# Two steps of the layer norm on VectorE written as sums along the free axis, in a two-layer graph attention kernel

## The chip, the cores and the metric

The kernel runs on one core of one Trainium2 chip. The metric is the device time of one execution in microseconds (us), as the median of several executions. The engines of a core are called as in the profile: PE is TensorE, which multiplies matrices and transposes (PEld is its loading of weights, which goes on beside the multiplications), DVE is VectorE, ACT is ScalarE, POOL is GpSimd and SP is SyncE, which issues most DMAs.

## The reference

Sixteen graphs ("batches") of 512 nodes with 256 features go through two layers. Layer 0 is an attention with 8 heads under an adjacency mask, layer 1 a graph attention with one head. After each layer the input is added and each row of 256 features is normalised:

```python
def _layernorm(x, axis=-1, eps=1e-05):
    m = jnp.mean(x, axis=axis, keepdims=True)
    v = jnp.var(x, axis=axis, keepdims=True)
    return (x - m) / jnp.sqrt(v + eps)
...
x = _layernorm(x + _L0_gnn_ref(x, adj, Wq, bq, Wk, bk, Wv, bv, Wo, bo), axis=-1)
x = _layernorm(x + _L1_gnn_ref(x, adj, W, a), axis=-1)
```

## The kernel before

A batch's 512 rows lie as T = 4 tiles of 128 rows, one row a partition. The attention of layer 0 is cut into U = 16 units of a batch: a unit u is one head and one half of the 512 query rows, that is two tiles s = 0 and 1 of 128 queries by 512 keys. Every engine has its own written-out order, a loop over the units, and the engines meet by semaphores alone. A unit goes through this chain: PE writes its scores into one of two PSUM banks (L376, one bank for each s); DVE adds the mask and takes the row's minimum (L898, `mask`, which gives `probs` and `row_min`); ACT takes the exponential (L688); DVE takes the reciprocal of the sum (L904, `rden`); POOL multiplies with it (L1210, `normalize`); PE transposes the result (L383); ACT (L695, L699) or DVE (L910) copies the transposes to SBUF as `pt`; PE multiplies them with the values (L399). The stages run ahead of each other: while PE transposes unit u, it writes the scores of unit u + 4, DVE masks u + 3, ACT takes the exponential of u + 3 and POOL normalises u + 1. The scores of a unit wait until DVE has masked the unit before in the same bank (semaphore `masked`).

Everything else hangs beside these units, at a place (u, step) that a table for each engine names (`dve_place`, `pool_place`, `act_place`, `pe_place`). In one pass of the loop there are the units of batch b, the projections of batch b + 1, layer 1 and the first norm of batch b - 1 and the second norm of batch b - 2. What the text below names of it:

- The first norm works on `y` (after layer 0), the second on `z` (after layer 1), each in halves of two tiles. DVE takes statistics of a row (`bn_stats`, L931 and L983) and puts them together to mean and variance (`bn_aggr`, L936 and L988) in `moments` and `moments2`, two numbers for each tile and row. Then `deviation_ready` adds epsilon to the variance in place (L925) and writes the negated mean (L926), each for two tiles, so 128 partitions by 2 elements. POOL takes the power -0.5 (L1215) and applies both (L1225 first norm, L1234 second norm).
- `deviation_ready` stands four times in a pass: `aggr0` at (15, 4), `aggr1` at (4, 0), `left_aggr0` at (5, 0) and `left_aggr1` at (6, 0). In the pass that the rows below show, from 423.6 to 474.5 us, these are the places at 427.3, 439.1, 442.3 and 446.4 us.
- Around (5, 0): POOL has `normalize` of unit 5 and then `add_bo` (L1252, x plus a bias, 128x512) in its order, PE transposes `x1` (L416) and multiplies layer 1's `h` (L424), ACT copies `h` to SBUF (L734 and L735), and PE then broadcasts one of its columns (L430).
- After the last batch `last_layer1` works tile by tile without units beside it; there `last_tile` does the two steps for one element a partition (L1074, L1076).

Of the kernel before, what the change touches and what calls it, by code (L numbers as in the profile page):

```python
# [20 lines left out]
F32R = mybir.dt.float32r  # L21
I32 = mybir.dt.int32
ALU = mybir.AluOpType
ACT = mybir.ActivationFunctionType

P = 128
EPS = 1e-5
# [5 lines left out]
def gat_kernel(nc, x, adj, Wq, bq, Wk, bk, Wv, bv, Wo, bo, W1, a1, out):  # L33
# [4 lines left out]
    T = N // P  # L38
# [18 lines left out]
    with ExitStack() as ctx:  # L57
        def sb(name, shape, dt=F32):
            return ctx.enter_context(nc.sbuf_tensor(name, shape, dt))
# [19 lines left out]
        neg_half = sb("neg_half", [P, T])  # L79
# [21 lines left out]

        y = sb("y", [P, T, D])
        stats = sb("stats", [P, T, 6])
        moments = sb("moments", [P, T, 2])

        neg_mean = sb("neg_mean", [P, 2, T])
        rstd = sb("rstd", [P, 2, T])
        x1 = sb("x1", [P, T, D])
        x1t = sb("x1t", [P, C, N])

# [7 lines left out]
        p1t = sb("p1t", [P, T, N])  # L118
        z = sb("z", [P, T, D])
        stats2 = sb("stats2", [P, T, 6])  # L120
        moments2 = sb("moments2", [P, T, 2])

        w_in = edge[:, :, :].rearrange("p a b -> p (a b)").rearrange("p (m c i) -> p m c i", m=4, c=C)
# [64 lines left out]
        moments_done = sem("moments_done")  # L189
        moments_ready = sem("moments_ready")  # L190
        rstd_done = sem("rstd_done")
# [27 lines left out]
        moments2_done = sem("moments2_done")  # L219
        moments2_ready = sem("moments2_ready")  # L220
        rstd2_done = sem("rstd2_done")
# [449 lines left out]
        def _(act):  # L671
# [30 lines left out]
            def edge_power(c, kt):  # L702

                wait(act, shift_added, 4 * c + kt + 1)
                nc.scalar.activation(edge[:, kt, :], edge[:, kt, :], ACT.Exp, bias=h[:, kt, 4:5]).then_inc(p1_done, 1)

# [168 lines left out]
        def _(dve):  # L875
            def x_low(a, c, bank):
                wait(dve, xt_hi_done, 2 * a + c + 1)
                nc.vector.tensor_tensor(xt_lo[:, c, :], bank[:, :], xt_hi[:, c, :].bitcast(F32), ALU.subtract  # L878
                                        ).then_inc(xt_lo_done, 1)

            def qk_low(a, n, lo, hi, tile, bias, bank):
                wait(dve, qk_hi_done, 4 * a + n + 1)
                nc.vector.scalar_tensor_tensor(lo[:, tile, :], bank[:, :], bias[:, tile:tile + 1],
                                               hi[:, tile, :].bitcast(F32), ALU.add, ALU.subtract
                                               ).then_inc(qk_lo_done, 1)

            def v_add(a, half, bank):
# [3 lines left out]
                                        bank[:, :].rearrange("p (t d) -> p t d", t=2),  # L891
                                        bias_v[:, None, :].broadcast_to([P, 2, D]), ALU.add).then_inc(v_new_done, 1)

            def mask(g, u, s):
# [3 lines left out]
                nc.vector.tensor_tensor_reduce(probs[:, u % RING, s, :], s_bank[:, s, :],  # L898
                                               mask0[:, 2 * place(u)[1] + s, :], 1.0, TOP, ALU.add, ALU.min,
                                               row_min[:, u % RING, s:s + 1]).then_inc(masked, 1)  # L900
# [11 lines left out]
            def residual(b, half):  # L912
# [5 lines left out]
                nc.vector.tensor_tensor(y[:, rows, :], m0[:, :].rearrange("p (t d) -> p t d", t=2),  # L918
                                        x_bo[:, rows, :], ALU.add).then_inc(y_done, 1)

            def deviation_ready(norm, moms, half, aggregated, before, done):

                rows = slice(2 * half, 2 * half + 2)
                wait_apart(dve, dve_passed, aggregated, before + 2 * half + 2)
                nc.vector.tensor_scalar(moms[:, rows, 1], moms[:, rows, 1], EPS, None, ALU.add).then_inc(done, 1)  # L925
                nc.vector.tensor_scalar(neg_mean[:, norm, rows], moms[:, rows, 0], -1.0, None, ALU.mult).then_inc(done, 1)  # L926

            def row_stats(b, half):
                wait(dve, y_done, 2 * b + half + 1)
# [3 lines left out]
            def row_moments(b, half):  # L933
                for t in (2 * half, 2 * half + 1):
                    wait_apart(dve, dve_passed, stats_done, 4 * b + t + 1)
                    nc.vector.bn_aggr(moments[:, t, :], stats[:, t, :]).then_inc(moments_done, 1)  # L936
                deviation_ready(0, moments, half, moments_done, 4 * b, moments_ready)

            def edge_mask(c, t):
# [45 lines left out]
            def left_moments(c, half):  # L985
                for t in (2 * half, 2 * half + 1):
                    wait_apart(dve, dve_passed, stats2_done, 4 * c + t + 1)
                    nc.vector.bn_aggr(moments2[:, t, :], stats2[:, t, :]).then_inc(moments2_done, 1)  # L988
                deviation_ready(1, moments2, half, moments2_done, 4 * c, moments2_ready)

# [11 lines left out]
            dve.wait_ge(s_qk_bias, 16 * 2)  # L1003
            nc.vector.tensor_scalar(bias_q[:, :], bias_q[:, :], -SCALE, None, ALU.mult).then_inc(consts_done, 1)
            nc.vector.memset(neg_half[:, :], -0.5).then_inc(consts_done, 1)
            dve.wait_ge(consts_done, 1)
            qk_low(0, 0, q_lo, q_hi, 0, bias_q, m0)
            qk_low(0, 1, k_lo, k_hi, 0, bias_k, m1)
# [51 lines left out]
            def last_tile(c, t):  # L1060
                wait(dve, p1_done, 4 * c + t + 1)
                nc.vector.reciprocal(rden1[:, t:t + 1], den1[:, t:t + 1]).then_inc(rden1_done, 1)
                wait(dve, pv1_done, 2 * c + t + 1)
                wait(dve, rden1_done, 2 * c + t + 1)
                wait(dve, z_right_done, c + 1)
                nc.vector.scalar_tensor_tensor(z[:, t, 0:O1], tail_z[t], rden1[:, t:t + 1], x1[:, t, 0:O1],  # L1066
                                               ALU.mult, ALU.add).then_inc(z_left_done, 1)
                wait(dve, z_left_done, 4 * c + t + 1)
                nc.vector.bn_stats(stats2[:, t, :], z[:, t, :]).then_inc(stats2_done, 1)  # L1069
                wait_apart(dve, dve_passed, stats2_done, 4 * c + t + 1)  # L1070
                nc.vector.bn_aggr(moments2[:, t, :], stats2[:, t, :]).then_inc(moments2_done, 1)  # L1071
                wait_apart(dve, dve_passed, moments2_done, 4 * c + t + 1)
                tile = slice(t, t + 1)
                nc.vector.tensor_scalar(moments2[:, tile, 1], moments2[:, tile, 1], EPS, None, ALU.add  # L1074
                                        ).then_inc(moments2_ready, 1)
                nc.vector.tensor_scalar(neg_mean[:, 1, tile], moments2[:, tile, 0], -1.0, None, ALU.mult  # L1076
                                        ).then_inc(moments2_ready, 1)

            def last_layer1(c):
# [108 lines left out]
        def _(pool):  # L1188
# [21 lines left out]
                    nc.gpsimd.tensor_scalar(p, p, rden[:, u % RING, s:s + 1], 1.0, ALU.mult, ALU.mult  # L1210
                                            ).then_inc(normed, 1)

            def inverse_deviation(norm, moms, rows, done):

                nc.gpsimd.tensor_tensor(rstd[:, norm, rows], moms[:, rows, 1], neg_half[:, rows], ALU.pow  # L1215
                                        ).then_inc(done, 1)

            def first_norm(c, half):
                rows = slice(2 * half, 2 * half + 2)
                wait_apart(pool, pool_passed, moments_ready, 4 * c + 2 * half + 2)  # L1220
                inverse_deviation(0, moments, rows, rstd_done)
                wait(pool, z_left_done, 4 * c - 2 + 2 * half)
                wait_apart(pool, pool_passed, rstd_done, 2 * c + half + 1)
                for t in (2 * half, 2 * half + 1):
                    nc.gpsimd.tensor_scalar(x1[:, t, :], y[:, t, :], neg_mean[:, 0, t:t + 1], rstd[:, 0, t:t + 1],  # L1225
                                            ALU.add, ALU.mult).then_inc(x1_done, 1)

            def second_norm(c, half):
                rows = slice(2 * half, 2 * half + 2)
                wait_apart(pool, pool_passed, moments2_ready, 4 * c + 2 * half + 2)  # L1230
                inverse_deviation(1, moments2, rows, rstd2_done)
                wait_apart(pool, pool_passed, rstd2_done, 2 * c + half + 1)
                for t in (2 * half, 2 * half + 1):
                    nc.gpsimd.tensor_scalar(z[:, t, :], z[:, t, :], neg_mean[:, 1, t:t + 1], rstd[:, 1, t:t + 1],  # L1234
                                            ALU.add, ALU.mult).then_inc(z_normed, 1)
# [31 lines left out]
            def last_layer1(c):  # L1267

                first_norm(c, 0)
                first_norm(c, 1)  # L1270
                second_norm(c - 1, 0)
                second_norm(c - 1, 1)
                right_output(c)
                for t in range(T):
                    tile = slice(t, t + 1)
                    wait_apart(pool, pool_passed, moments2_ready, 4 * c + 2 * t + 2)
                    inverse_deviation(1, moments2, tile, rstd2_done)
                    wait_apart(pool, pool_passed, rstd2_done, 2 * c + t + 1)
                    nc.gpsimd.tensor_scalar(z[:, t, :], z[:, t, :], neg_mean[:, 1, tile], rstd[:, 1, tile],
                                            ALU.add, ALU.mult).then_inc(z_normed, 1)  # L1280
# [70 lines left out]
```

## Time and profile before

| | us |
|---|---|
| median of 3 runs (lowest to highest) | 864.32 (862.85 to 864.92) |
| the profiled execution | 864.09 |
| its span, first to last instruction | 862.3 |
| PE busy in the span | 835.3 (97%) |
| DVE busy | 744.8 (86%) |
| ACT busy | 719.2 (83%) |
| POOL busy | 618.4 (72%) |

Busy is the time in which at least one instruction of the engine is recorded as running. An instruction that waits for something inside the engine counts as busy too, so a long duration can hold a wait. The clock granted to TensorE is 0.995 of its full 2.4 GHz over the span. A pass of the loop takes 50.87 us.

### The profile page before, as it was taken

How to read it: one execution, taken by the hardware profiler on the slowest of the kernel's cores; microseconds unless marked ns; L12 is line 12 of the kernel's file. 1: busy time of each engine (PE TensorE's matmuls, PEld its weight loads, DVE VectorE, ACT ScalarE, POOL GpSimd, SP SyncE). 2: the span in 40 equal slices, each digit the busy share in tenths (PEclk: the TensorE clock that was granted, in tenths of full speed). 3: DMA queues.
4: the chain of work that ended last, by engine and by line, in shares of the span. 5: the costliest groups of instructions: out<-in, count | busy, mean ns of one | idle time of the engine just before them, and what ended most of it. 6: DMA issues, size and time to landing. Idle time of an engine off the chain costs nothing. (4 is left out here: it accounts for less than half of the span.)

```text
span 862.3 us, 25071 instructions
## 1 busy us (share of the span) xinstructions
PE 835.3 (97%) x6916; PEld 685.9 (80%) x6916; DVE 744.8 (86%) x2304; ACT 719.2 (83%) x1732; POOL 618.4 (72%) x860
## 2 busy tenths in 40 slices
PE   7899999999999999999999999999999999999976
PEld 5577888887878888787888888888788888878665
DVE  4978889889898999989989998999989898998955
ACT  3898898988888888888988888798888889888833
POOL 2646577776877868776886877777687777768853
PEclk9999999999999999999999999999999999999998
DMA  6413142332414233241423324232332423323001
GB/s 203 115 47 97 53 102 63 94 91 70 100 58 101 60 98 86 73 102 56 103 67 91 79 79 100 64 94 76 82 88 70 103 63 95 83 76 96 27 1 49
DMA packets 56575, 70.16 MB, mean 81 GB/s; under 512 B 13536, under 2 KB 31584, under 8 KB 56544
## 3 DMA queue, kind: packets, MB, share of 16 engines
q1 hardware_dynamic: 55904, 68.73, 30.1%
q0 software_dynamic: 256, 0.52, 0.2%
q10 hardware_dynamic: 384, 0.52, 0.2%
q8 instruction: 15, 0.25, 0.1%
q14 instruction: 16, 0.13, 0.1%
HBM read 11.01 MB, written 8.39 MB: 22 GB/s over the span
## 5 line engine op out<-in xcount | busy, mean ns | idle before, releaser
L1210 POOL TENSOR_SCALAR probs<-probs,rden 128x512 f32<-128x512 f32 x512 | 347.3, 690 | 184.7 <-DVE rden L904 182.2
L688 ACT ACTIVATE probs<-probs,row_min 128x512 f32<-128x512 f32 x512 | 375.3, 735 | 18.9 <-DVE row_min L898 18.9
L898 DVE CUSTOM_DVE_ANT_0 probs<-s_bank,mask 128x512 f32<-128x512 f32 x512 | 337.1, 682 | 32.2 <-PE s_bank L376 30.4
L383 PE MATMUL pt_bank<-ident,probs 128*128 128x128 f32 x2048 | 270.3, 273 | 4.8 <-DVE pt L910 1.4
L383 PEld LDWEIGHTS pt_bank<-ident,probs 128*128 128x128 f32 x2048 | 236.9, 141 | 41.6 <-POOL probs L1210 8.1
L376 PE MATMUL s_bank<-k_stack,q_stack 96*128 96x512 f32 x512 | 201.2, 452 | 3.8 <-DMA k_stack<-k_lo 1.7
L695 ACT COPY pt<-pt_bank 128x512 f32<-128x512 f32 x256 | 150.9, 590 | 25.6 <-PE pt_bank L383 24.8
L399 PE MATMUL o_bank<-pt,v_cur 128*32 128x256 f32 x2048 | 123.8, 382 | 0.8 <-ACT pt L695 0.8
L376 PEld LDWEIGHTS s_bank<-k_stack,q_stack 96*128 96x128 f32 x512 | 88.4, 189 | 32.1 <-DVE row_min L898 11.3
L688 ACT ACTIVATION_READ_ACCUMULATOR probs<-probs,row_min 128x1 f32 x512 | 104.1, 203 | 0.0
L399 PEld LDWEIGHTS o_bank<-pt,v_cur 128*32 128x32 f32 x2048 | 60.2, 109 | 44.4 <-issue 10.6
L910 DVE COPY pt<-pt_bank 128x512 f32<-128x512 f32 x128 | 87.6, 685 | 2.1 <-PE pt_bank L383 1.8
L1241 POOL TENSOR_TENSOR edge<-edge,shift_rows 128x512 f32<-128x512 f32 x60 | 76.1, 1288 | 0.7
L699 ACT COPY pt<-pt_bank 128x512 f32<-128x512 f32 x128 | 74.3, 580 | 0.0
L408 PE MATMUL m<-wo,ot 128*128 128x256 f32 x256 | 63.3, 380 | 0.7 <-ACT ot L721 0.7
L458 PE MATMUL m<-h,edge 128*128 128x129 f32 x480 | 58.3, 275 | 0.0
L458 PEld LDWEIGHTS m<-h,edge 128*128 128x128 f32 x480 | 57.1, 192 | 0.7
L1215 POOL TENSOR_TENSOR rstd<-moments,neg_half 128x2 f32<-128x2 f32 (+1 forms) x66 | 45.6, 691 | 15.5 <-DVE neg_mean L926 8.3
L349 PE MATMUL m<-xt_hi,qkv_hi 128*128 128x512 f32 x128 | 54.5, 426 | 0.5 <-DVE xt_lo L878 0.5
L350 PE MATMUL m<-xt_lo,qkv_hi 128*128 128x512 f32 x128 | 51.6, 403 | 0.0
L351 PE MATMUL m<-xt_hi,qkv_lo 128*128 128x512 f32 x128 | 51.2, 400 | 0.0
L408 PEld LDWEIGHTS m<-wo,ot 128*128 128x128 f32 x256 | 46.1, 190 | 6.1 <-ACT ot L721 1.2
(115 smaller groups left out, 1258.2 us busy)
## 6 DMA issues: line engine op xcount, KB each, us to landing
q_stack<-q_hi SPq DMA_DIRECT2D x252, 64.0 KB, 2.0
k_stack<-k_hi SPq DMA_DIRECT2D x248, 64.0 KB, 2.0
x_in<-in_x_dram SPq DMA_DIRECT2D x16, 512.0 KB, 3.6
q_stack<-q_lo SPq DMA_DIRECT2D x128, 64.0 KB, 2.0
k_stack<-k_lo SPq DMA_DIRECT2D x124, 64.0 KB, 2.0
out_dram<-z SPq DMA_DIRECT2D x15, 512.0 KB, 3.0
probs<-in_adj_dram SPq DMA_DIRECT2D x1, 1024.0 KB, 7.0
out_dram<-z SPq DMA_DIRECT2D x4, 128.0 KB, 1.7
```

What stands on the lines that cost most here:

```text
L376: nc.tensor.matmul(s_bank[:, s, :], q_stack[:, head, q_tile], k_stack[:, head, :], start=True, stop=True).then_inc(scores_done, 1)
L383: mm = nc.tensor.transpose(pt_bank[:, s, kt, :], probs[:, u % RING, s, kt * P:(kt + 1) * P], ident[:, :])
L399: mm = nc.tensor.matmul(o_bank[j * DH:(j + 1) * DH, 0:HALF], v_cur[:, kt, head * DH:(head + 1) * DH], pt[:, G * (quad % 2) + j, kt, :], st ...
L408: mm = nc.tensor.matmul(m0[:, i * D:(i + 1) * D], ot[:, c, rows], wo[:, c, :], start=(c == 0), stop=(c == C - 1))
L458: mm = nc.tensor.matmul(bank[:, i * (O1 + 1):(i + 1) * (O1 + 1)], edge[:, kt, (2 * half + i) * P:(2 * half + i + 1) * P], h[:, kt, F:F + O ...
L688: nc.scalar.activation(p, p, ACT.Exp, bias=row_min[:, u % RING, s:s + 1], scale=-1.0, accum_out=den[:, u % RING, s:s + 1]).then_inc(exp_do ...
L695: nc.scalar.copy(pt[:, u % (2 * G), :, 0:P], pt_bank[:, 0, :, :]).then_inc(pt0_done, 1)
L699: nc.scalar.copy(pt[:, u % (2 * G), :, P:HALF], pt_bank[:, 1, :, :]).then_inc(pt1_done, 1)
L898: nc.vector.tensor_tensor_reduce(probs[:, u % RING, s, :], s_bank[:, s, :], mask0[:, 2 * place(u)[1] + s, :], 1.0, TOP, ALU.add, ALU.min, ...
L910: nc.vector.tensor_copy(pt[:, u % (2 * G), :, P:HALF], pt_bank[:, 1, :, :]).then_inc(pt1_done, 1)
L1210: nc.gpsimd.tensor_scalar(p, p, rden[:, u % RING, s:s + 1], 1.0, ALU.mult, ALU.mult).then_inc(normed, 1)
L1241: nc.gpsimd.tensor_tensor(edge[:, kt, :], edge[:, kt, :], shift_rows[:, :], ALU.add).then_inc(shift_added, 1)
```

## The change

`moments` and `moments2` get a third column that holds epsilon, set once near the start by two memsets. Instead of adding a constant in place, DVE sums the variance and that column along the free axis (`tensor_reduce`, add) into a tile of its own, `variance`. Instead of a multiplication by -1, it sums the mean, one element long, with the negated output. POOL's power reads `variance`. Counts and places of the instructions are the same, apart from the two memsets. The same replacement is made in `last_tile`.

```diff
-        moments = sb("moments", [P, T, 2])
+        moments = sb("moments", [P, T, 3])
...
+        variance = sb("variance", [P, 2, T])
...
-                nc.vector.tensor_scalar(moms[:, rows, 1], moms[:, rows, 1], EPS, None, ALU.add).then_inc(done, 1)
-                nc.vector.tensor_scalar(neg_mean[:, norm, rows], moms[:, rows, 0], -1.0, None, ALU.mult).then_inc(done, 1)
+                nc.vector.tensor_reduce(variance[:, norm, rows], moms[:, rows, 1:3], AXIS.X, ALU.add).then_inc(done, 1)
+                nc.vector.tensor_reduce(neg_mean[:, norm, rows], moms[:, rows, 0:1], AXIS.X, ALU.add, negate=True
+                                        ).then_inc(done, 1)
...
-                    nc.vector.bn_aggr(moments[:, t, :], stats[:, t, :]).then_inc(moments_done, 1)
+                    nc.vector.bn_aggr(moments[:, t, 0:2], stats[:, t, :]).then_inc(moments_done, 1)
...
             nc.vector.memset(neg_half[:, :], -0.5).then_inc(consts_done, 1)
+            nc.vector.memset(moments[:, :, 2], EPS)
+            nc.vector.memset(moments2[:, :, 2], EPS)
             dve.wait_ge(consts_done, 1)
...
-                nc.gpsimd.tensor_tensor(rstd[:, norm, rows], moms[:, rows, 1], neg_half[:, rows], ALU.pow
+                nc.gpsimd.tensor_tensor(rstd[:, norm, rows], variance[:, norm, rows], neg_half[:, rows], ALU.pow
```

DVE's order at (5, 0) of the loop, before the change: the last copy of unit 4, `left_aggr0` (L988, L925, L926), `left_stats1` (L983) and the reciprocal for unit 6:

```order
L910 COPY pt<-pt_bank 128x4x128
L988 BN_AGGR moments<-stats 128x2 x2
L925 TENSOR_SCALAR moments<-moments 128x2
L926 TENSOR_SCALAR neg_mean<-moments 128x2
L231 REGISTER_ALU
L983 BN_STATS stats<-z 128x6 x2
L904 RECIPROCAL rden<-den 128x2
```

The same place with the change:

```order
L912 COPY pt<-pt_bank 128x4x128
L991 BN_AGGR moments<-stats 128x2 x2
L927 TENSOR_REDUCE variance<-moments 128x2
L928 TENSOR_REDUCE neg_mean<-moments 128x2
L233 REGISTER_ALU
L986 BN_STATS stats<-z 128x6 x2
L906 RECIPROCAL rden<-den 128x2
```

No instruction has moved; two have another operation, and the first of them another output. The other lines have new numbers alone.

## Rows read from the trace of the kernel before

**Rows 1.** Stretches (us), busy of each engine (instructions), granted clock, DMA share, GB/s

```profile
423.60:474.50 50.90, 50.79 (x430) 42.07 (x429) 45.96 (x143) 44.28 (x108) 38.53 (x54) 1.00 0.32 83
...
447.00:453.00 6.00, 5.89 (x52) 4.68 (x53) 5.21 (x17) 6.00 (x16) 5.78 (x10) 1.00 0.06 20
```

**Rows 2.** DVE by line: busy us, mean ns, idle before

```profile
L925 DVE TENSOR_SCALAR moments<-moments 128x2 f32<-128x2 f32 x62 | 30.2, 487 | 9.2
L926 DVE TENSOR_SCALAR neg_mean<-moments 128x2 f32<-128x2 f32 x62 | 26.5, 427 | 0.0
```

**Rows 3.** Two single lines: duration ns as min/median/max, first and last start

```profile
L926 DVE TENSOR_SCALAR neg_mean<-moments x62: 155/163/1349, 73.3 to 839.4; 128x2 f32<-128x2 f32 x62
...
L904 DVE RECIPROCAL rden<-den x256: 141/156/168, 24.0 to 821.4; 128x2 f32<-128x2 f32 x128
```

**Rows 4.** DVE in order of time around (5, 0): start us, us taken

```profile
441.90 0.24 DVE L988 BATCH_NORM_AGGREGATE moments<-stats 128x2 f32<-128x6 f32 x2
442.29 0.64 DVE L925 TENSOR_SCALAR moments<-moments 128x2 f32<-128x2 f32 x1
442.83 1.34 DVE L926 TENSOR_SCALAR neg_mean<-moments 128x2 f32<-128x2 f32 x1
...
444.81 0.66 DVE L898 CUSTOM_DVE_ANT_0 probs<-s_bank,mask 128x512 f32<-128x512 f32 x1
...
446.40 0.17 DVE L925 TENSOR_SCALAR moments<-moments 128x2 f32<-128x2 f32 x1
...
446.87 0.69 DVE L898 CUSTOM_DVE_ANT_0 probs<-s_bank,mask 128x512 f32<-128x512 f32 x1 [0.16 <-PE s_bank L376]
```

**Rows 5.** POOL in order of time, the same stretch

```profile
441.54 1.36 POOL L1210 TENSOR_SCALAR probs<-probs,rden 128x512 f32<-128x512 f32 x2
442.86 1.28 POOL L1252 TENSOR_TENSOR x_bo<-x_in,bias_o 128x512 f32<-128x512 f32 x1
...
446.91 1.36 POOL L1210 TENSOR_SCALAR probs<-probs,rden 128x512 f32<-128x512 f32 x2 [0.46 <-DVE rden L904]
...
450.21 2.70 POOL L1210 TENSOR_SCALAR probs<-probs,rden 128x512 f32<-128x512 f32 x4
```

**Rows 6.** ACT in order of time, the same stretch

```profile
445.52 0.72 ACT L688 ACTIVATE probs<-probs,row_min 128x512 f32<-128x512 f32 x1 [0.44 <-DVE row_min L898]
...
447.42 0.47 ACT L734 COPY h<-m 128x402 f32<-128x402 f32 x1
...
451.04 0.59 ACT L699 COPY pt<-pt_bank 128x512 f32<-128x512 f32 x1
```

**Rows 7.** PE in order of time, the same stretch

```profile
443.02 0.71 PE L376 MATMUL s_bank<-k_stack,q_stack 96*128 96x512 f32 x2
...
447.62 0.49 PE L376 MATMUL s_bank<-k_stack,q_stack 96*128 96x512 f32 x1
448.12 0.65 PE L430 MATMUL m<-ident,h 128*128 128x128 f32 x4
448.53 0.48 PE L376 MATMUL s_bank<-k_stack,q_stack 96*128 96x512 f32 x1
448.85 1.04 PE L383 MATMUL pt_bank<-ident,probs 128*128 128x128 f32 x8
...
451.07 1.33 PE L383 MATMUL pt_bank<-ident,probs 128*128 128x128 f32 x8
```

**Rows 8.** Waits over the whole span: us in total, times, longest us

```profile
PEld m L430 <- ACT h L735: 4.4, 14, 0.3
```

**Rows 9.** DVE in order of time, at (15, 4) and after it

```profile
427.30 0.97 DVE L925 TENSOR_SCALAR moments<-moments 128x2 f32<-128x2 f32 x1
...
431.99 0.17 DVE L973 RECIPROCAL rden<-m 128x2 f32<-128x2 f32 x1 [0.50 <-PE m L458]
```

**Rows 10.** DVE in order of time, at the start and after the last unit

```profile
12.44 0.75 DVE L883 SCALAR_TENSOR_TENSOR q_lo<-m,bias_q,q_hi 128x512 fp32r<-128x512 f32 x1 [2.98 <-ACT q_hi L682]
...
832.96 0.17 DVE L973 RECIPROCAL rden<-m 128x2 f32<-128x2 f32 x1 [4.79 <-PE m L458]
```

More of the change, by code:

```diff
@@ L23 @@
 ALU = mybir.AluOpType
+AXIS = mybir.AxisListType
 ACT = mybir.ActivationFunctionType
@@ L120, in gat_kernel @@
         stats2 = sb("stats2", [P, T, 6])
-        moments2 = sb("moments2", [P, T, 2])
+        moments2 = sb("moments2", [P, T, 3])
         w_in = edge[:, :, :].rearrange("p a b -> p (a b)").rearrange("p (m c i) -> p m c i", m=4, c=C)
@@ L987, in left_moments @@
                     wait_apart(dve, dve_passed, stats2_done, 4 * c + t + 1)
-                    nc.vector.bn_aggr(moments2[:, t, :], stats2[:, t, :]).then_inc(moments2_done, 1)
+                    nc.vector.bn_aggr(moments2[:, t, 0:2], stats2[:, t, :]).then_inc(moments2_done, 1)
                 deviation_ready(1, moments2, half, moments2_done, 4 * c, moments2_ready)
@@ L1070, in last_tile @@
                 wait_apart(dve, dve_passed, stats2_done, 4 * c + t + 1)
-                nc.vector.bn_aggr(moments2[:, t, :], stats2[:, t, :]).then_inc(moments2_done, 1)
+                nc.vector.bn_aggr(moments2[:, t, 0:2], stats2[:, t, :]).then_inc(moments2_done, 1)
                 wait_apart(dve, dve_passed, moments2_done, 4 * c + t + 1)
                 tile = slice(t, t + 1)
-                nc.vector.tensor_scalar(moments2[:, tile, 1], moments2[:, tile, 1], EPS, None, ALU.add
+                nc.vector.tensor_reduce(variance[:, 1, tile], moments2[:, tile, 1:3], AXIS.X, ALU.add
                                         ).then_inc(moments2_ready, 1)
-                nc.vector.tensor_scalar(neg_mean[:, 1, tile], moments2[:, tile, 0], -1.0, None, ALU.mult
+                nc.vector.tensor_reduce(neg_mean[:, 1, tile], moments2[:, tile, 0:1], AXIS.X, ALU.add, negate=True
                                         ).then_inc(moments2_ready, 1)
@@ L1211, in normalize, with inverse_deviation @@
                                             ).then_inc(normed, 1)
-            def inverse_deviation(norm, moms, rows, done):
-                nc.gpsimd.tensor_tensor(rstd[:, norm, rows], moms[:, rows, 1], neg_half[:, rows], ALU.pow
+            def inverse_deviation(norm, rows, done):
+                nc.gpsimd.tensor_tensor(rstd[:, norm, rows], variance[:, norm, rows], neg_half[:, rows], ALU.pow
                                         ).then_inc(done, 1)
@@ L1220, in first_norm @@
                 wait_apart(pool, pool_passed, moments_ready, 4 * c + 2 * half + 2)
-                inverse_deviation(0, moments, rows, rstd_done)
+                inverse_deviation(0, rows, rstd_done)
                 wait(pool, z_left_done, 4 * c - 2 + 2 * half)
@@ L1230, in second_norm @@
                 wait_apart(pool, pool_passed, moments2_ready, 4 * c + 2 * half + 2)
-                inverse_deviation(1, moments2, rows, rstd2_done)
+                inverse_deviation(1, rows, rstd2_done)
                 wait_apart(pool, pool_passed, rstd2_done, 2 * c + half + 1)
@@ L1276, in last_layer1 @@
                     wait_apart(pool, pool_passed, moments2_ready, 4 * c + 2 * t + 2)
-                    inverse_deviation(1, moments2, tile, rstd2_done)
+                    inverse_deviation(1, tile, rstd2_done)
                     wait_apart(pool, pool_passed, rstd2_done, 2 * c + t + 1)
```

## The prediction

> **What bounds the kernel now.** The stretches come first. In one pass of the loop PE is recorded as busy for 50.79 of 50.90 us, at full clock, DVE for 45.96, ACT for 44.28, POOL for 38.53 [rows 1]. So 14 passes run at PE's pace, and microseconds saved on DVE count only where PE waits for something that hangs on DVE. A matmul's duration can hide a wait, so I then read PE in order of time, looking for the same instructions standing further apart at one place than at another.
>
> The lines of DVE come second, because the two replaced instructions stand out there. For two elements a partition they take 487 and 427 ns on average, while the reciprocal, also two elements, never takes more than 168 [rows 2, 3]. L926 itself has a median of 163 and a longest of 1349 ns [rows 3]: usually it is as cheap as the reciprocal, and sometimes it waits inside.
>
> The order of time around (5, 0) shows for what. L925 starts at 442.29 and ends at 442.93; POOL's two normalisations from 441.54 end at 442.90. L926 follows and ends at 444.17; POOL's `add_bo`, started at 442.86, ends at 444.14 [rows 4, 5]. Twice this `tensor_scalar` finishes just behind the POOL instruction that was running when it began. Just before, two L988, which also read and write SBUF, got through in 0.24 us beside the same normalisations [rows 4]. So it is this operation that waits for POOL, not any small DVE instruction.
>
> The third view is the path from there to PE. After the late L926 come statistics, a reciprocal and the mask of unit 8, L898 at 444.81 [rows 4]. ACT had been idle 0.44 us for it when its exponential started at 445.52 [rows 6]. From there ACT has no idle row until the last copy of unit 7 at 451.04, and in 447 to 453 it is busy 6.00 of 6.00 us [rows 1, 6]. PE meets this chain twice:
>
> - L430 needs ACT's copies of `h`, which begin at 447.42 only [rows 6]. It starts 0.50 us after the scores at 447.62; after the scores at 448.53 the next matmul starts 0.32 us later [rows 7]. So 0.18 us are lost. PEld's wait for this copy occurs 14 times over the span [rows 8], once a pass.
> - The eight transposes from 451.07 take 1.33 us, the eight from 448.85 take 1.04 [rows 7]. The second four need ACT's copy from 451.04, which ends at 451.63 [rows 6], and POOL's second multiplication of the four from 450.21, a chain that began at 446.91 after 0.46 us of waiting for DVE's reciprocal [rows 5]. So 0.29 us are lost.
>
> **The change, part by part.** *What one sum costs.* No `tensor_reduce` is in the trace. Its nearest rows are the reciprocal (141 to 168 ns, same shape and sides) [rows 3] and, as the upper end, the L925 it replaces with its waits (487) [rows 2]. I take 0.16 us, because it reads one SBUF operand as the reciprocal and L988 do, and those run through beside POOL. Per pass two pairs wait now: L925 at (15, 4) with 0.97 us [rows 9], and the pair at (5, 0) with 0.64 and 1.34 [rows 4]. Busy time of DVE should fall by 62 x (487 + 427 - 2 x 160) ns = 36.8 us. The question is what of it PE sees.
>
> A rule speaks against this replacement: the Trainium skill, "VectorE: DVE Perf Modes", section "Rules for kernel authors", says of `tensor_reduce` on a hot path to expect one element a cycle and calls it the slowest DVE op. For two to four elements the rate hardly matters: with the roughly 150 fixed cycles of the same page's section "Side-by-side: where the cycles go for N=2048 bf16" and its 0.96 GHz, my estimate from that page is (150 + 4) / 0.96 = 160 ns, so the sum is the same by the page as by the rows. The other page that bears on it, "SBUF — State Buffer", section "Who interferes with whom", says that `tensor_scalar` can take the port pair shared with GpSimd, whole or not at all, and that `tensor_reduce` on trn2 never does. With the first half the trace agrees (L926's 1.34 us behind `add_bo`); of the second no row here shows anything.
>
> *The pair at (5, 0).* It ends 444.17 - 442.29 = 1.88 us after its start; two sums in 0.32 end 1.56 earlier. The mask at 444.81 could then start at 443.25 but needs PE's scores from 443.02, which last to 443.73 for both banks and thus to about 443.5 for the first [rows 7]: about 1.2 us earlier. That is more than ACT's 0.44 idle, so ACT goes on without it and its chain comes 0.44 us earlier. `h` is copied by 0.44 earlier, more than the 0.18 PE lost; the copy for the transposes ends at 451.63 - 0.44 = 451.19, and PE, 0.18 earlier itself, wants it at 451.07 + 0.44 - 0.18 = 451.33. POOL's normalisations from 446.91 start up to 1 us earlier. Both waits go: 0.18 + 0.29 = 0.47 us a pass, x 14 = 6.6 us.
>
> *What is late next.* The mask of unit 9 at 446.87 waits for PE's own scores, 0.16 us [rows 4]; it stays. Later in the pass I found every long DVE and ACT chain begun by an idle that ends with PE, so they come earlier with it.
>
> *The pair at (15, 4).* L925's 0.97 us fall to 0.16: 0.8 us of DVE. Nothing of it reaches PE: DVE then catches up and stands idle 0.50 us at 431.99 for PE's sums of layer 1 [rows 9]. If that cover went, up to 0.8 - 0.5 = 0.3 us a pass would count; I take 0.
>
> *The two undisturbed pairs* (446.40, L925 at 0.17 [rows 4], and the one at (4, 0) like it): 0.17 against 0.16, so 0. *The memsets* stand in front of an idle of 2.98 us in which DVE waits for ACT's first projection [rows 10]: 0. *After the last unit* DVE stands idle for 4.79 us behind the first pair [rows 10], and `last_tile` exchanges single-element instructions for others of the same kind: 0, with a few hundredths either way. *POOL* reads a tile of its own in place of every second element of `moments`: 0.
>
> The sum against the profiled execution: 864.09 - 6.6 = 857.5 us. That execution lies 0.2 us under the median of the runs, well inside their spread; I leave it at that.
>
> **The rivals.**
>
> *Half of it.* Of the two PE waits only one goes, because another chain ends just behind. For it speaks that the second wait has two enders, ACT's copy and POOL's multiplication, a few hundredths apart; against it that both hang on the same late DVE. Left would be 14 x 0.18 = 2.5 or 14 x 0.29 = 4.1 us: 861.6 or 860.0.
>
> *No change, as PE does not see it.* ACT's work would be held by PE and not by DVE. For it speaks that PE is busy nearly without a gap [rows 1]; against it ACT's named idle for `row_min` [rows 6] and the 14 waits for `h` [rows 8]. 864.
>
> *No change, as the sums wait too.* If the sums waited for POOL like the instructions that they replace, all would stay at 864. Against it: L988 and L904 never do [rows 3, 4].
>
> *Slower: the sum itself is long.* Let one take x us. At (5, 0) the pair saves 1.88 - 2x; at (6, 0) the pair, now about 0.24 to its end, costs 2x - 0.24 more, and the mask behind it has 0.16 to spare [rows 4]. So from 4x = 1.88 + 0.24 + 0.16, x = 0.57, that mask is late, and PE's scores at 447.62 begin when it ends. From there each 0.1 us costs 0.4 us a pass; at x = 0.69 the loss equals the gain of 0.47. At x = 0.8 it is 0.92 us a pass, and of the gain only 0.28 is left: 14 x 0.64 = 9 us, 873. The page's word of the slowest DVE op would speak for this; against it is that no DVE row with a handful of elements goes above 0.18 us unless it waits for POOL.
>
> **How the numbers follow.** Both waits gone: 0.70. Half: 0.12. No change, by either road: 0.13. Slower: 0.05. A difference under 0.3%, 2.6 us, can hardly be told from none here. Nearly all of the first two cases is beyond it: faster 0.80, same 0.15, slower 0.05. The likeliest time is 857.5 us. Its own range is 855.5 (the 0.3 us a pass from (15, 4) counted in half) to 859.5 (a third of the gain met by waits that now lie just behind). For eight in ten I go from 855.0 up to 862.0, which takes in the half gain and leaves out no change and slower.
>
> **What would show it.** In the changed kernel's profile every execution of the two sums at 0.14 to 0.2 us, the longest too; DVE's busy time down by some 37 us; no ACT idle before the exponential of the mask at (5, 0); L430 about 0.32 us after the scores before it; the transposes of unit 8 at 1.04 us; a pass of 50.4 instead of 50.87 us. The prediction is wrong in its first step if a sum takes as long as POOL's instruction beside it. It is wrong in its second if the sums are short and a pass is still 50.87 us long, and then the row that ends PE's wait at `h` or at unit 8 says what was overlooked.

## The result, and the profile after

| | before | after |
|---|---|---|
| median of the runs, us (lowest to highest) | 863.59 (861.55 to 864.92, 4 runs) | 854.46 (853.27 to 855.78, 4 runs) |
| ratio after to before, 95% interval | | 0.9897 [0.9870, 0.9923] |
| profiled execution, and its span | 864.09, 862.3 | 853.9, 852.1 |
| start to the first score (L376, now L378) | 19.83 | 17.99 |
| a pass, mean over ten | 50.867 | 50.320 |
| first score to last score | 796.62 | 789.08 |
| last score to the end | 45.83 | 45.03 |

The change makes the kernel 1.03% faster. The median lies 0.5 us under the lower edge of the range given, 855.0, and 3.0 us under the forecast of 857.5. A pass is here the distance from a score of one batch to the same score of the next. It became 0.547 us shorter, where 0.47 was forecast. The stretch between the first and the last score became 7.54 us shorter; the rest of the profile's 10.2 us lies at the start (1.84) and in the tail (0.80).

The two sums, one line each: engine, operation, count, shortest, median and longest duration in ns, first and last start.

```profile
L927 DVE TENSOR_REDUCE variance<-moments x62: 156/158/160, 71.2 to 829.8; 128x2 f32<-128x4 f32 x62
...
L928 DVE TENSOR_REDUCE neg_mean<-moments x62: 144/145/148, 71.2 to 829.8; 128x2 f32<-128x2 f32 x62
```

The longest of 62 is 160 and 148 ns; the same two steps took up to 1.34 us in one place before [rows 3, 4]. Summed over their executions they take 18.8 us instead of the 56.7 of [rows 2]. The Trainium skill, "SBUF — State Buffer", section "Who interferes with whom", says that `tensor_reduce` on trn2 never contends with GpSimd for the port pair; these rows agree.

One pass and the six microseconds around the copies of `h`, the counterpart of [rows 1]: stretch, length, then busy time of PE, PEld, DVE, ACT and POOL (with instructions), granted clock, DMA share, GB/s.

```profile
418.60:468.90 50.30, 50.30 (x429) 42.09 (x428) 43.72 (x142) 44.10 (x108) 38.41 (x54) 1.00 0.32 83
441.85:447.85 6.00, 6.00 (x61) 5.13 (x63) 5.71 (x18) 6.00 (x18) 4.69 (x8) 1.00 0.07 23
```

DVE has lost 2.24 us of a pass, but the pass only 0.55: the bound is PE as before. ACT is still busy without a gap behind (5, 0); its whole chain stands earlier against PE.

DVE in order of time around (5, 0): start us, us taken, the operation, and in brackets idle time before it and what ended it.

```profile
436.90 0.24 DVE L991 BATCH_NORM_AGGREGATE moments<-stats 128x2 f32<-128x6 f32 x2
437.30 0.16 DVE L927 TENSOR_REDUCE variance<-moments 128x2 f32<-128x4 f32 x1 [0.15 <-DVE moments L991]
437.37 0.15 DVE L928 TENSOR_REDUCE neg_mean<-moments 128x2 f32<-128x2 f32 x1
437.43 0.75 DVE L986 BATCH_NORM_STATS2 stats<-z 128x6 f32<-128x256 f32 x2
...
438.71 0.69 DVE L900 CUSTOM_DVE_ANT_0 probs<-s_bank,mask 128x512 f32<-128x512 f32 x1 [0.46 <-PE s_bank L378]
```

POOL's row beside the two sums; the normalisation runs to 437.89, and neither sum waits for it:

```profile
436.54 1.35 POOL L1215 TENSOR_SCALAR probs<-probs,rden 128x512 f32<-128x512 f32 x2
```

Against [rows 4] the pair ends 0.22 us after its start instead of 1.88, and the mask of unit 8 now waits 0.46 us for PE's scores: DVE is no longer late there. ACT, in order of time, shows no idle row before the exponential that stood 0.44 us idle in [rows 6], and copies `h` straight behind unit 8's exponentials:

```profile
438.80 0.73 ACT L690 ACTIVATE probs<-probs,row_min 128x512 f32<-128x512 f32 x1
...
441.88 0.49 ACT L736 COPY h<-m 128x402 f32<-128x402 f32 x1
```

PE in order of time, the counterpart of [rows 7]:

```profile
442.64 0.50 PE L378 MATMUL s_bank<-k_stack,q_stack 96*128 96x512 f32 x1
442.98 0.60 PE L432 MATMUL m<-ident,h 128*128 128x128 f32 x4
443.34 0.48 PE L378 MATMUL s_bank<-k_stack,q_stack 96*128 96x512 f32 x1
443.65 1.04 PE L385 MATMUL pt_bank<-ident,probs 128*128 128x128 f32 x8
...
445.87 1.04 PE L385 MATMUL pt_bank<-ident,probs 128*128 128x128 f32 x8
```

The broadcast of `h` (L432, L430 before) starts 0.34 us after the scores instead of 0.50, and from score to score around it pass 0.70 us instead of 0.91. The transposes of unit 8, the last row, take 1.04 instead of 1.33. So 0.21 and 0.29 us have gone at the two places that were named. The list of waits of the whole span no longer holds the 14 waits for `h` of [rows 8], and of POOL's late products only a few are left: the total, the times and the longest (8.1, 31 and 0.7 before).

```profile
PEld pt_bank L385 <- POOL probs L1215: 1.3, 4, 0.5
```

### The profile page after: what moved, and what is told of

Its sections match the earlier page's. It is cut to its first block and busy times, and to the rows that moved or that the text cites. A ratio compares the mean times of both kernels' runs of the same rounds, so it can differ in the third digit from the quotient of the medians.

```text
span 852.1 us, 25073 instructions
## 1 busy us (share of the span) xinstructions
PE 827.6 (97%) x6916; PEld 685.5 (80%) x6916; DVE 712.2 (84%) x2306; ACT 717.8 (84%) x1732; POOL 618.5 (73%) x860
## 5 line engine op out<-in xcount | busy, mean ns | idle before, releaser
L378 PE MATMUL s_bank<-k_stack,q_stack 96*128 96x512 f32 x512 | 201.0, 451 | 4.1 <-DVE row_min L900 1.9
L378 PEld LDWEIGHTS s_bank<-k_stack,q_stack 96*128 96x128 f32 x512 | 88.2, 189 | 32.0 <-issue 11.2
L1220 POOL TENSOR_TENSOR rstd<-variance,neg_half 128x2 f32<-128x2 f32 (+1 forms) x66 | 45.5, 690 | 13.4 <-DVE neg_mean L928 7.5
```

The costliest lines, as they stand in the source:

```text
L378: nc.tensor.matmul(s_bank[:, s, :], q_stack[:, head, q_tile], k_stack[:, head, :], start=True, stop=True).then_inc(scores_done, 1)
```

## The experiments

The table has them all. The pass and the first score are of one profile each, the rest of all runs. The kernel before had 863.87 us in the set of the first four, 863.88 in that of the next four and 863.26 beside the last.

| kernel | us (lowest to highest, runs) | ratio to before | pass | first score | last score to end |
|---|---|---|---|---|---|
| sums at (5, 0) only | 855.65 (854.86 to 856.46, 4) | 0.9906 [0.9873, 0.9940] | 50.346 | 20.23 | 45.17 |
| sums everywhere but (5, 0) | 862.85 (858.96 to 864.84, 10) | 0.9988 [0.9969, 1.0007] | 50.803 | 17.73 | 44.56 |
| scalars, one element each | 856.76 (854.70 to 859.60, 7) | 0.9922 [0.9896, 0.9947] | 50.397 | 17.79 | 44.77 |
| scalars, own tile | 863.78 (861.39 to 866.72, 10) | 1.0001 [0.9980, 1.0021] | 50.867 | 18.73 | 45.91 |
| after, again | 853.91 (853.57 to 856.44, 4) | 0.9892 [0.9872, 0.9911] | 50.307 | 17.62 | 45.03 |
| `bend0` later | 855.02 (854.44 to 856.45, 4) | 0.9897 [0.9880, 0.9913] | 50.340 | 19.74 | 44.63 |
| one long sum more | 856.00 (855.88 to 856.12, 2) | 0.9906 [0.9886, 0.9926] | 50.332 | 18.02 | 46.62 |
| three long sums more | 866.84 (863.47 to 868.05, 8) | 1.0039 [1.0016, 1.0061] | 50.951 | 17.53 | 47.40 |
| first as sum, second as scalar | 855.47 (854.92 to 856.49, 4) | 0.9911 [0.9891, 0.9931] | 50.339 | 17.47 | 44.72 |

**Where in the pass the gain arises.** Two kernels share the change out between the place (5, 0) and the three other places. In `deviation_ready`, for the first of them (the second has `not (...)`):

```diff
-                nc.vector.tensor_reduce(variance[:, norm, rows], moms[:, rows, 1:3], AXIS.X, ALU.add).then_inc(done, 1)
...
+                if norm == 1 and half == 0:
+                    nc.vector.tensor_reduce(variance[:, norm, rows], moms[:, rows, 1:3], AXIS.X, ALU.add).then_inc(done, 1)
...
+                else:
+                    nc.vector.tensor_scalar(variance[:, norm, rows], moms[:, rows, 1], EPS, None, ALU.add).then_inc(done, 1)
+                    nc.vector.tensor_scalar(neg_mean[:, norm, rows], moms[:, rows, 0], -1.0, None, ALU.mult).then_inc(done, 1)
```

> The two sums stand at (5, 0) alone (left_aggr0), and after the last unit; the other three places keep two-element scalar instructions, which write the tile of their own. Theory (PE sees only the wait at (5, 0)): a pass of 50.32 us as in the changed kernel, and its time, 854 to 857 us. Rival (every microsecond of DVE counts a little, so the 0.8 us at (15, 4) count too): a pass of about 50.5 us and 857 to 860 us.

> The opposite: sums at three places and after the last unit, scalar instructions at (5, 0) alone. Theory: the pair at (5, 0) still takes about 1.9 us, a pass stays at 50.87 us, the time at 862 to 864.5 us. Rival (the 0.8 us at (15, 4) count): a pass of 50.7 us, 860 to 861.5 us.

With the sums at (5, 0) alone the pass is 50.346 us, so 0.521 of the 0.547 come from this one place. With the sums everywhere else it is 50.803, which is 0.064 less than before, about as far from the theory's 50.87 as from the rival's 50.7; the time, 862.85, lies in the theory's range. The two parts add up to 0.585, within a few hundredths of the whole. The lines of the second kernel (mean ns behind the busy time) show what waits:

```profile
L933 DVE TENSOR_SCALAR neg_mean<-moments 128x2 f32<-128x2 f32 x15 | 19.0, 1265 | 0.0
L932 DVE TENSOR_SCALAR variance<-moments 128x2 f32<-128x2 f32 x15 | 9.0, 600 | 2.2
L928 DVE TENSOR_REDUCE variance<-moments 128x2 f32<-128x4 f32 x47 | 7.4, 157 | 7.2 <-DVE moments L943 4.9 <-DVE moments L995 2.3
L929 DVE TENSOR_REDUCE neg_mean<-moments 128x2 f32<-128x2 f32 x47 | 6.8, 146 | 0.0
```

The 15 pairs at (5, 0) hold 28 of the 42 us that all four lines take, and 0.52 us of the pass; the other 47 pairs gave DVE back some 14 us (their scalars take 16.1 + 12.2 us in the first kernel, these sums 7.4 + 6.8) and the pass 0.06.

**What makes the scalars wait.** Either the operation on two elements waits for POOL, or its writing in place into a tile that POOL reads does. One kernel keeps the scalars but cuts them into one element each, twice as many instructions; another keeps them at two elements and lets them write into a tile of their own, as the sums do:

```diff
+                for t in (2 * half, 2 * half + 1):
+                    one = slice(t, t + 1)
+                    nc.vector.tensor_scalar(moms[:, one, 1], moms[:, one, 1], EPS, None, ALU.add).then_inc(done, 1)
+                    nc.vector.tensor_scalar(neg_mean[:, norm, one], moms[:, one, 0], -1.0, None, ALU.mult
+                                            ).then_inc(done, 1)
```

> No sums: the instructions of the kernel before, each two-element one cut into two with one element a partition (248 in place of 124). Theory (what waits for POOL is the two-element form, not the operation; single-element ones took 0.14 to 0.15 us after the last unit): none longer than 0.2 us, a pass of 50.3 to 50.4 us, 854 to 857 us. Rival (this operation waits for POOL in any form): durations up to 1.3 us remain, a pass of 50.87 us or more, 863 us or more.

> Two-element scalar instructions at all four places, but the sum with epsilon goes into the tile of its own that the change brings, not back into the moments; POOL reads that tile. Theory (the operation waits for POOL): durations up to 1.3 us, a pass of 50.87 us, 862 to 865 us. Rival (writing in place, or POOL's reading of the moments, made the wait): a pass of 50.3 us and 854 to 857 us.

The lines of the first of these kernels, and its first scalar at (5, 0) with POOL's row beside it:

```profile
L927 DVE TENSOR_SCALAR moments<-moments 128x1 f32<-128x1 f32 x124 | 17.1, 149 | 9.7 <-DVE moments L939 0.3 <-issue 0.2
L928 DVE TENSOR_SCALAR neg_mean<-moments 128x1 f32<-128x1 f32 x124 | 16.4, 143 | 0.0
```

```profile
439.16 0.15 DVE L927 TENSOR_SCALAR moments<-moments 128x1 f32<-128x1 f32 x1
```

```profile
438.42 1.36 POOL L1213 TENSOR_SCALAR probs<-probs,rden 128x512 f32<-128x512 f32 x2
```

The lines of the second:

```profile
L933 DVE TENSOR_SCALAR neg_mean<-moments 128x2 f32<-128x2 f32 x62 | 33.3, 537 | 0.0
L932 DVE TENSOR_SCALAR variance<-moments 128x2 f32<-128x2 f32 x62 | 22.4, 362 | 9.2
```

The same operation on one element takes 143 to 149 ns in the mean and at most 155 in 248 executions, so it does not wait; on two elements it waits, in place or not, and the kernel is as slow as before. So it is the form, a `tensor_scalar` over two elements from SBUF to SBUF. The Trainium skill, "VectorE: DVE Perf Modes", section "What auto-detection actually checks", says that an operation with one source, if the performance modes are enabled for it, takes the mode that uses both ports when source and destination are in SBUF and their outermost non-unit dimensions are both even or equal; two elements are such a dimension, one element has none, and the rows agree. Against the sums this kernel's pass is 0.08 us longer. All of it lies between the first scores of the units 4 and 5, which stand 3.23 us apart here and 3.15 in after (3.18 in before; means over ten passes). What does it is open.

**Two waits that follow from each other.** At (5, 0) the first scalar waited for POOL's normalisation and the second for the addition behind it. If the second only met the addition because the first was held, one sum does as well as two:

```diff
                 nc.vector.tensor_reduce(variance[:, norm, rows], moms[:, rows, 1:3], AXIS.X, ALU.add).then_inc(done, 1)
-                nc.vector.tensor_reduce(neg_mean[:, norm, rows], moms[:, rows, 0:1], AXIS.X, ALU.add, negate=True
-                                        ).then_inc(done, 1)
+                nc.vector.tensor_scalar(neg_mean[:, norm, rows], moms[:, rows, 0], -1.0, None, ALU.mult).then_inc(done, 1)
```

> The kernel after, in which deviation_ready keeps the variance plus epsilon as a sum and negates the mean by the two-element scalar again, everywhere. Theory (at place (5,0) the two scalars of before meet two operations of GpSimd one after the other, and only because the first is held until the normalisation has ended does the second meet the addition behind it): with the variance done in 0.16 us the second scalar meets the tail of the normalisation alone, so its duration there is at most some 0.55 us instead of 1.34, the spare time of the place covers nearly all of it, and the pass is 50.32 to 50.37 us, the time 854 to 857 us. Rival (each of the two scalars had its own share, 0.48 and 1.18 us of 1.66, so that keeping the long one keeps most of the loss): its duration stays near 1.3 us, the pass is some 50.7 us and the time near 861 us.

DVE of this kernel in order of time at (5, 0), and then POOL:

```profile
438.40 0.16 DVE L927 TENSOR_REDUCE variance<-moments 128x2 f32<-128x4 f32 x1
438.48 0.58 DVE L928 TENSOR_SCALAR neg_mean<-moments 128x2 f32<-128x2 f32 x1
```

```profile
437.68 1.36 POOL L1214 TENSOR_SCALAR probs<-probs,rden 128x512 f32<-128x512 f32 x2
439.00 1.28 POOL L1256 TENSOR_TENSOR x_bo<-x_in,bias_o 128x512 f32<-128x512 f32 x1
```

The scalar ends at 439.06, the normalisation at 439.04; it no longer meets the addition, and takes 0.58 us instead of 1.34 [rows 4]. The pass is 50.339 us, 0.02 more than with both sums. The rival's 50.7 is refuted: the 1.18 us that the second scalar lost before were a consequence of the 0.48 of the first.

**How much the place covers.** The after kernel with one, and with three, further sums over 512 elements in front of the statistics at (5, 0), into a tile that nothing reads (work on top, nothing left out):

```diff
             def left_moments(c, half):
+                for i in range(1 if half == 0 else 0):
+                    nc.vector.tensor_reduce(spare[:, i, :], qkv_lo[:, 0, :, :].bitcast(F32), AXIS.X, ALU.add)
```

> The changed kernel with one more sum over 512 elements at (5, 0), whose result nobody reads: about 0.6 us more of DVE. Theory (DVE waits 0.46 us for PE's scores there, and ACT takes the mask 0.56 us after it is made, so 1.0 us is covered): a pass of 50.32 to 50.36 us, 854 to 857 us. Rival (gain in proportion to DVE's time, 0.55 us a pass for 1.56): a pass of 50.53 us, 857 to 859 us.

> Three such sums: about 1.8 us more of DVE at (5, 0), 0.25 more than the two waits of the kernel before. Theory (1.0 us is covered, what goes beyond it reaches PE one for one): 0.8 us a pass come back, 51.1 us, 865 to 869 us, slower than the kernel before. Rival (in proportion): a pass of 50.95 us, 863 to 865 us.

DVE with one and with three of them, in order of time:

```profile
437.17 0.68 DVE L991 TENSOR_REDUCE spare<-qkv_lo 128x2 f32<-128x512 f32 x1
437.76 0.24 DVE L994 BATCH_NORM_AGGREGATE moments<-stats 128x2 f32<-128x6 f32 x2
```

```profile
440.13 1.86 DVE L991 TENSOR_REDUCE spare<-qkv_lo 128x2 f32<-128x512 f32 x3
441.90 0.24 DVE L994 BATCH_NORM_AGGREGATE moments<-stats 128x2 f32<-128x6 f32 x2
```

One sum puts what follows back by 437.76 - 437.17 = 0.59 us, and the pass grows by 0.012. Three put it back by 441.90 - 440.13 = 1.77, and it grows by 0.631. So the cost is not proportional: if what goes beyond the cover reaches PE one for one, the first 1.77 - 0.63 = 1.14 us are covered. The kernel before gives the same figure: its pair took 1.88 us instead of 0.22, 1.66 more, and lost 0.547 a pass, so 1.11 were covered. With three sums both waits of before are back, under the names that they had (total, times, longest):

```profile
PEld pt_bank L386 <- POOL probs L1218: 8.0, 29, 0.8
...
PEld m L433 <- ACT h L738: 5.8, 14, 0.4
```

and PE's rows, with 0.61 us from the scores to the broadcast of `h` (0.50 before) and 1.34 for unit 8's transposes (1.33):

```profile
445.88 0.49 PE L379 MATMUL s_bank<-k_stack,q_stack 96*128 96x512 f32 x1
446.49 0.65 PE L433 MATMUL m<-ident,h 128*128 128x128 f32 x4
...
449.43 1.34 PE L386 MATMUL pt_bank<-ident,probs 128*128 128x128 f32 x8
```

For the pass of this kernel the theory's number, 51.1 us, was too high, and the proportional rival's, 50.95, came out; its time, 866.84 us, lies in the theory's range and above the rival's. The kernel with one sum tells them apart. In both kernels the tail is longer too, by 1.6 and 2.4 us. The place is met once more after the last unit, but one sum of 0.59 us does not account for 1.6, and the rest has not been taken apart.

**A wait that is left.** After the change the scores of unit 14 still seemed to wait for DVE's masks, and these for an instruction `bend0` of layer 1 (L959) in front of them. It was moved by one unit:

```diff
-                "lowest2": (8, 2), "lowest3": (9, 0), "q0": (9, 2), "k0": (9, 2), "bend0": (10, 0),
+                "lowest2": (8, 2), "lowest3": (9, 0), "q0": (9, 2), "k0": (9, 2), "bend0": (11, 0),
```

> The changed kernel with DVE's first bend moved from (10, 0) to (11, 0), behind the masks of unit 13, to bring the masks earlier for which PE waits 0.12 us at the scores of unit 14. Theory (that wait is DVE's): the wait goes, a pass of 50.2 us, 852.5 to 855 us. Rival (the 0.75 us come back at (11, 0) or at the shift behind it): a pass of 50.3 to 50.6 us, 854 to 859 us.

The pass is 50.340 us, 0.02 longer than after's, and the two scores of unit 14 start 0.32 us apart in both kernels, where those of unit 15 start 0.24 apart. The theory of this wait has failed; what ends it is open.

**The kernel after once more**, as a control in the second set of runs:

> The changed kernel once more, to see what of its profile repeats. Theory (the 1.8 us by which its first scores came earlier are chance, the passes are the change): a pass of 50.32 us again, the first scores anywhere from 17.7 to 20.3 us, as in the four experiments before. Rival (the change speeds up the start too): first scores at 18.0 us. The time 854 to 857 us by both.

Its pass, 50.307 us, and its median, 853.91, repeat the result. Its first score, at 17.62 us, comes early again; the kernel with `bend0` later, which has the same start, has it at 19.74, so that the rival is out.

## Why the prediction was right and where it was wrong

**The sum is short and does not wait: right.** 0.16 us were taken; the rows after have 0.158 and 0.145. The rivals "no change, as the sums wait too" and "slower: the sum itself is long" are out. The rule weighed there, that `tensor_reduce` is the slowest DVE op (the Trainium skill, "VectorE: DVE Perf Modes", section "Rules for kernel authors"), decided nothing with two to four elements: its 0.145 and 0.158 us lie on either side of the reciprocal's 0.156 [rows 3]. DVE's busy time fell by 32.6 us (744.8 to 712.2), where 36.8 was forecast. The two lines themselves lost 56.7 - 18.8 = 37.9; busy time counts overlapping instructions once, and where the other 5 us went has not been taken apart.

**It is the pair at (5, 0) that counts: right.** That place alone gives 0.521 us of 0.547, and the other places 0.064. The prediction put the latter at 0. In the trace after, PE has made up 0.03 us between the first scores of the units 4 and 5, behind the pair at (15, 4). The sums there are not shown to be the cause: the kernel with the scalars in their own tile, whose pair at (15, 4) still waits, has 0.02 of it.

**The path: right.** ACT's idle of 0.44 us at (5, 0) has gone, L432 follows the scores by 0.34 us, and unit 8's transposes take 1.04. Both waits went, so "half of it" and "PE does not see it" are out. The kernel with three long sums brings both waits back by adding DVE work at this place, which shows the path from the other side.

**The size of a term: too small.** "0.18 + 0.29 = 0.47 us a pass" measured 0.547. The transposes' 0.29 was exact. The 0.18 for L430 compared two distances of one row to the next (0.50 and 0.32). Taken over the whole stretch from score to score it is 0.91 - 0.70 = 0.21, since the broadcast itself also ran 0.05 shorter once it no longer waited. Of the rest, 0.03 stand near unit 5. Over 14 passes this makes about 1 us; the stretch from first to last score lost 7.54 instead of 6.6.

**Start and tail, put at 0: the step that failed.** The medians differ by 9.1 us in the first set of runs and by 863.88 - 853.91 = 10.0 in the second, of which the loop gives 7.5. So 1.6 to 2.4 us lie outside the loop. The forecast missed the median by 3.0 us: 1.6 of them are these, 0.9 the loop's term, and 0.5 come from the start of the sum, 864.09, since the four runs of before have their median at 863.59. The profiles show where the part outside the loop lies.

- *The start.* PE's first matmuls of 512 columns stand some 0.43 us apart before and 0.23 after. Pieces of PE's order of time, of before and then of after:

```profile
10.02 0.63 PE L349 MATMUL m<-xt_hi,qkv_hi 128*128 128x512 f32 x1
10.44 0.63 PE L350 MATMUL m<-xt_lo,qkv_hi 128*128 128x512 f32 x1
```

```profile
9.73 0.39 PE L351 MATMUL m<-xt_hi,qkv_hi 128*128 128x512 f32 x1
9.96 0.39 PE L352 MATMUL m<-xt_lo,qkv_hi 128*128 128x512 f32 x1
```

The stretch from 8.9 to 13.4 us (columns as in the stretches above), of before:

```profile
8.90:13.40 4.50, 4.50 (x11) 3.48 (x11) 1.30 (x4) 0.69 (x1) 0.00 (x0) 1.00 0.81 277
```

and of after:

```profile
8.90:13.40 4.50, 4.48 (x21) 3.56 (x22) 2.19 (x7) 1.48 (x3) 0.00 (x0) 1.00 0.86 299
```

PE had transposed since 5.68 and 5.55 us and stood idle for 0.55 us ahead of the first of these matmuls in both; why the clock rose later in before is not shown. The change does not decide it either: the kernel with the sums at (5, 0) only has the slow start too (first record at 13.86, first score at 20.23) and yet the gain, and the one with the sums everywhere else has the fast start (8.58 and 17.73) without it. The 1.84 us are therefore the clock's and need not be the change's. The first two passes differ in the same way: in the kernel with the scalars in their own tile they take 94.4 us instead of before's 91.3, and its clock stands at the lower level in two stretches, from 25.0 and from 42.1 us.
- *The tail*, 0.80 us. Of it 0.48 lie before DVE's L1057 (29.10 us after the last score before, 28.62 after), where PE works with gaps, at a granted clock of 0.54 before and 0.59 after in seven such microseconds. Nearly all of it is at four transposes, in before and then in after, behind which PE's next matmul starts 1.80 us after the first of them in before (841.35) and 1.33 in after (831.48):

```profile
839.55 1.12 PE L416 MATMUL m<-ident,x 128*128 128x128 f32 x4 [1.92 <-POOL x L1225]
```

```profile
830.15 0.66 PE L418 MATMUL m<-ident,x 128*128 128x128 f32 x4 [1.90 <-POOL x L1230]
```

Both follow an idle of 1.9 us, but the recorded clock fell to its lower level at 839.53 us in before, just ahead of them, and at 830.92 in after, behind them. Another 0.35 lie between L1057 and the first `z` (6.54 and 6.19 us), where one L942 took 1.37 us in before and one L945 took 1.01 in after, instead of 0.68. The kernel with the scalars in their own tile has before's long tail (45.91) and its slow transposes (1.11 us); the short tails (44.6 to 45.2) come with and without the gain in the loop. Whether the change has a part in when the clock falls is open.

So the range's lower edge was wrong in kind: it reached down only for the cover at (15, 4), and held nothing for what differs outside the loop. In the two profiles the clock makes 1.84 and nearly 0.5 us of that. The runs of the kernel before spread over 859.7 to 866.2 us in the later sets; where in the execution they differ is not on record. The ratio's interval is 6.7 to 11.2 us in time, so 6.6 lies just outside, and the loop's 7.5 inside. What of the remaining 1.6 to 2.4 us of the medians belongs to the change and what to the spread stays open.

## What to carry to other kernels

A tiny instruction that is usually as short as its neighbours but sometimes takes over a microsecond is waiting inside, and a trace shows for what by the end that it shares with an instruction of another engine; compare its shortest and longest duration first. Here another operation, or the same on one element, removed the wait without moving anything, and only the place where the delay exceeds its cover is worth it: one place of four gave nearly all, and the first microsecond of delay cost next to nothing. Take the price of a wait from the distance between two rows that stand on both sides of it, and before start and tail are put at 0, look at PE's pace and clock there and widen the range by what they can do.

## What the runs showed of the hardware that was not expected

- A wait of one small instruction begets the next: 0.48 us of waiting pushed the second scalar into POOL's next instruction and cost another 1.18; with the first one a sum, the second waits 0.4 us and meets the first POOL instruction only.
- A DVE instruction that reads two tiles from SBUF (L942, L945 in after) was held up beside POOL as well, and held it up. In the tail of before, DVE and then POOL in order of time:

```profile
846.88 1.37 DVE L942 CUSTOM_DVE_ANT_0 edge<-edge,mask 128x512 f32<-128x512 f32 x1
```

```profile
846.51 1.19 POOL L1246 TENSOR_TENSOR z<-h,x 128x512 f32<-128x512 f32 x1 [3.10 <-DMA out_dram<-z]
```

In the tail of after, the same two engines:

```profile
837.02 0.68 DVE L945 CUSTOM_DVE_ANT_0 edge<-edge,mask 128x512 f32<-128x512 f32 x1
...
838.29 1.01 DVE L945 CUSTOM_DVE_ANT_0 edge<-edge,mask 128x512 f32<-128x512 f32 x1
```

```profile
837.10 1.64 POOL L1251 TENSOR_TENSOR z<-h,x 128x512 f32<-128x512 f32 x1 [3.10 <-DMA out_dram<-z]
```

The other L942 take 0.67 to 0.68 us. In before POOL began first, and DVE's instruction ended 0.55 us behind it (848.25 and 847.70). In after a first L945 was running when POOL began, and POOL took 0.45 us longer than before; the L945 at 838.29 then ended 0.56 us behind POOL. In these three meetings whoever came second waited.
